# The attention layer's loop over pairs of graphs as straight code, and the split of q one unit behind its projection

**Profile.** How to read it: one execution, slowest core, us unless ns; L and a number is a source line. 1 busy time by engine, 2 the same in 40 slices (tenths; PEclk the granted TensorE clock), 3 DMA queues, 4 the chain that set the end, 5 groups by cost and what they waited for, 6 DMA issues and landing times.

```text
span 3263.9 us, 56684 instructions
## 1 busy us (share of the span) xinstructions
PE 3139.7 (96%) x18528; PEld 1547.4 (47%) x18528; DVE 2656.6 (81%) x5102; ACT 1696.8 (52%) x3155; POOL 1673.7 (51%) x919
## 2 busy tenths in 40 slices
PE   7999999998999999999999799999999999999997
PEld 3444444435555555555555444444444444444442
DVE  5899999997766667666676389999999999999998
ACT  3444454446666666656665345444445454444443
POOL 3566666663333333333333246666666666666665
PEclk9999999999999999999999899999999999999999
DMA  3233323331011001110000323233333333233331
GB/s 122 107 130 129 129 106 123 119 129 43 33 43 55 32 33 33 43 55 32 33 33 31 119 88 130 109 124 129 129 122 124 132 123 130 108 124 129 129 113 68
DMA packets 117814, 303.89 MB, mean 93 GB/s; under 512 B 7008, under 2 KB 91360, under 8 KB 99232
## 3 DMA queue, kind: packets, MB, share of 16 engines
q1 hardware_dynamic: 114464, 296.63, 24.8%
q10 hardware_dynamic: 3200, 5.60, 0.5%
HBM read 250.70 MB, written 51.51 MB: 93 GB/s over the span
## 4 chain that ended last, share of the span: by engine, by line
PE 88%; DVE 5%; issue 3%; ACT 2%; DMA 1%; POOL 0%; DVEq 0%; SPq 0%; ACTq 0%; POOLq 0%
PE bank L534 23%; PE bank L564 15%; PE bank L567 15%; PE bank L672 7%; PE bank L684 5%; PE bank L705 5%; PE bank L693 4%; PE bank L665 4%; PE bank L715 4%; PE bank L589 2%; DVE wts L1132 2%; PE bank L527 2%; PE bank L540 2%; PE bank L544 1%; ACT hb L801 1%
## 5 line engine op out<-in xcount | busy, mean ns | idle before, releaser
L1132 DVE SCALAR_TENSOR_TENSOR wts<-vb,ucol,bank 128x512 f32<-128x512 f32 x2304 | 1528.3, 738 | 109.9 <-PE bank L567 91.5
L534 PE MATMUL bank<-wcat,hnT 128*128 128x384 f32 x2304 | 798.9, 494 | 3.3 <-ACT hnT L797 3.3
L564 PE MATMUL bank<-wts,negm 128*32 128x512 f32 x4608 | 674.6, 597 | 15.9 <-DVE wts L1132 15.7
L567 PE MATMUL bank<-wts,negm 128*3 128x512 f32 x4608 | 669.8, 594 | 0.0
L1461 POOL TENSOR_SCALAR hn<-zb,rinv 128x512 f32<-128x512 f32 x384 | 266.7, 696 | 654.4 <-DVE rinv L1262 384.6
L534 PEld LDWEIGHTS bank<-wcat,hnT 128*128 128x128 f32 x2304 | 420.2, 190 | 368.1 <-issue 82.9
L1270 DVE COPY wts<-bank 128x512 f32<-128x512 f32 x384 | 260.2, 678 | 171.7 <-PE bank L693 171.3
L1385 POOL TENSOR_TENSOR o<-o,rcp 128x1536 f32<-128x1536 f32 x46 | 128.0, 2782 | 485.7 <-ACT o L837 485.7
L991 ACT ACTIVATE zb<-accT,nmax 128x512 f32<-128x512 f32 x384 | 275.8, 718 | 148.7 <-DVE nmax L1254 134.4
L801 ACT ACTIVATE hb<-bank 128x384 f32<-128x384 f32 x192 | 94.4, 491 | 430.4 <-PE bank L534 430.4
L1254 DVE CUSTOM_DVE_ANT_0 accT<-bank,negm 128x512 f32<-128x512 f32 x384 | 263.6, 687 | 66.5 <-PE bank L684 49.2
(11 more groups left out here) (100 smaller groups left out, 4197.4 us busy)
## 6 DMA issues: line engine op xcount, KB each, us to landing
vb<-vd SPq DMA_DIRECT2D x144, 1024.0 KB, 6.6
out<-res SPq DMA_DIRECT2D x64, 768.0 KB, 3.6
xin<-out SPq DMA_DIRECT2D x46, 768.0 KB, 4.9
maskb<-adj_t SPq DMA_DIRECT2D x48, 512.0 KB, 7.2
res<-out SPq DMA_DIRECT2D x16, 768.0 KB, 4.7
xin<-x SPq DMA_DIRECT2D x14, 768.0 KB, 4.6
maskb<-adj SPq DMA_DIRECT2D x16, 256.0 KB, 6.3
wcat<-gat_w ACTq DMA_DIRECT2D x2, 1152.0 KB, 9.1
```

The source lines that it names most:

```text
L534: last = nc.tensor.matmul(bank[:, 0:D], hnT[:, c, n * P:(n + 1) * P], wcat[:, c, cols], start=c == 0, stop=c == KC - 1)
L564: nc.tensor.matmul(acc[32 * q:32 * q + 32, :], vals[:, s, t, Q * g + q, :], wts[:, v % 2, tt, q, :], start=t == 0, stop=t == NT - 1, tile_ ...
L567: last = nc.tensor.matmul(den[32 * q:32 * q + GROUPS, :], dden[:, s, t, Q * g + q, 2 - g:5 - g], wts[:, v % 2, tt, q, :], start=g == 0 and ...
L1132: last = nc.vector.scalar_tensor_tensor(out=wts[:, v % 2, tt, q, :], in0=vb[:, Q * g + q, :], scalar=ucol[:, s, t, Q * g + q:Q * g + q + 1 ...
```

**Timings so far.**

| | before |
|---|---|
| median of 3 runs | 3265.27 us |
| the profiled execution | 3265.67 us, span 3263.9 us |
| PE (TensorE) busy | 3139.7 us, 96% |
| DVE (VectorE) busy | 2656.6 us, 81% |
| ACT (ScalarE) busy | 1696.8 us, 52% |
| POOL (GpSimd) busy | 1673.7 us, 51% |

**Reference program.**

```python
h = relu(layernorm(x)); x = x + gnn0(h, adj)      # 12 heads, gated
h = relu(layernorm(x)); x = x + mha(h, adj)       # the middle layer
h = relu(layernorm(x)); x = x + gnn2(h, adj)
h = relu(layernorm(x)); x = x + gnn3(h, adj)

def mha(h, mask):                                 # x: 16 graphs x 512 nodes x 384
    q, k, v = heads(h @ Wq + bq), heads(h @ Wk + bk), heads(h @ Wv + bv)   # 6 heads of 64
    scores = einsum('bhqd,bhkd->bhqk', q, k) / sqrt(64)
    probs = softmax(scores + where(mask, 0, -9e15))
    return (probs @ v) @ Wf + bf
```

**Modification.** The loop over pairs of graphs of the middle layer (`Fori`) is written out for all engines, so the hardware runs one straight sequence for 16 graphs. The order of work of a unit is kept, but for the split: a q is split one unit behind its projection, a k two units behind, as before. The first graph keeps its own places.

```diff
@@ mha_units
-            for u in range(CUT):
+            for u in range(UNITS):
                 at(0, 0, u, False, True)
                 if between is not None:
                     between(u)
-            with eng.Fori(0, B // 2 - 1) as j:
-                for s in range(2):
-                    i = j * 2 + s
-                    for u in range(CUT, UNITS):
-                        at(i, s, u, True, True)
-                    for u in range(CUT):
-                        at(i + 1, 1 - s, u, True, True)
-            for u in range(CUT, UNITS):
-                at(B - 2, 0, u, True, True)
+            for i in range(1, B - 1):
+                for u in range(UNITS):
+                    at(i, i % 2, u, True, True)
             for u in range(UNITS):
                 at(B - 1, 1, u, True, False)
@@ sync engine
-                with sp.Fori(0, B // 2 - 1) as j:
-                    for s in range(2):
-                        turn(j * 2 + s, s, True)
-                        next_x(j * 2 + s)
+                for i in range(B - 2):
+                    turn(i, i % 2, True)
+                    next_x(i)
@@ scalar engine, between
-                    if u == CUT - 1:
+                    if u == AT_PV - 2:
                         act.wait_ge(res_ready, before)
@@ vector engine, at
-                    if nxt and TASK_AT.get(u - 2) in SPLIT:
-                        split(i + 1, TASK_AT[u - 2])
-                    if prev and TASK_AT.get(u - 2 + UNITS) in SPLIT:
-                        split(i, TASK_AT[u - 2 + UNITS])
-                    if prev and LATE_AT.get(u - 2) in SPLIT:
-                        split(i, LATE_AT[u - 2])
+                    for back, kind in ((1, "q"), (2, "k")):
+                        if nxt and (TASK_AT.get(u - back) in SPLIT and MTASKS[TASK_AT[u - back]][0] == kind):
+                            split(i + 1, TASK_AT[u - back])
+                        if prev and (LATE_AT.get(u - back) in SPLIT and MTASKS[LATE_AT[u - back]][0] == kind):
+                            split(i, LATE_AT[u - back])
```

More of the change, by code:

```diff
@@ L79 @@
 OUT_AT = {6: 0, 7: 1, 8: 2, 9: 3}
-CUT = 11
 AT_X = 16
```

**After the run.** The kernel needs nearly the same time, 0.45% less.

| | before | after |
|---|---|---|
| median | 3265.29 us (6 runs) | 3250.29 us (6 runs, 3248.20 to 3252.13) |
| ratio | | 0.9955, 95% interval 0.9942 to 0.9968 |
| span of the profiled execution | 3263.9 us | 3249.6 us |

The account below looks back on a forecast made before the run. TensorE was taken to bound the middle layer. Removing the loop's turns (11 to 15 us) and moving the split of q (10 to 15) summed to 21 to 30, taken as 25: 3240 us, range 3229 to 3253.

Parts of the forecast that it names:

- TensorE bounds the middle layer, so only its idle time can be won: Middle layer, graph without a loop turn: TensorE busy 66.07 of 67.09 us, so only its standing still can be won.
- The turn costs 1.6 to 2.2 us: Middle layer's loop turn: VectorE's pause delays TensorE's scores; straight code saves this for each of 7, 11 to 15 us.
- The split of q one unit earlier is worth 10 to 15 us: Each graph's v projection waits about 1.0 us for q's split; ending it earlier saves up to 15 us, 10 to 15 kept.
- only part of it return at the split of k: Next v projection: part of the gain may return, as TensorE asks for k's unmoved split about a microsecond sooner.
- Straight code might add a pause in issue to each graph: Counter-case, code brought in for five engines: 15 pauses of 2.37 us cost 36 us, about 3276 us; slower 0.05.
- The sum, 25 us less: Whole kernel: turn and split of q together save 21 to 30 us, taken as 25, giving 3240 us.

**Why the time fell, and by less than forecast.**

The main cause of the 15.0 us is the turn of the hardware loop on VectorE. With the loop written out and the split of q left in place the kernel took 3253.93 us against 3266.25 before, 12.3 us of gain. With only VectorE put back into the loop it took 3264.13 us, and with only VectorE out of it 3250.39. Over the whole middle layer the traces say the same: of the 14.3 us, straight code with the old split has 10.7 and the new split the other 3.6.

- **TensorE bounds the middle layer, so only its idle time can be won: right.** It was busy 66.07 of 67.09 us in a graph without a turn, and in the kernel in which the last of these waits was removed 65.40 of 65.40, at a granted clock of 1.00.
- **The turn costs 1.6 to 2.2 us, through VectorE's pause in issue and the scores that wait for its maximum: right in mechanism and size.** The mean was 1.98 us. The count was one too high: seven runs of the loop's body have six turns, so 11.9 us by the trace, inside the forecast 11 to 15. VectorE pauses 1.91 to 2.48 us at each of the six turns of the three kernels in which it loops, with no engine named as releaser, and straight code shows no such pause there. The Trainium skill, page "Runtime: NRT & Kernel Launch", section "Instruction fetch mechanics", says that instructions are prefetched in sequence only and that a taken branch out of the pages at hand stalls until its target is fetched. The traces agree for VectorE and ScalarE in that both pause at their turns (1.91 to 2.48 and 3.17 to 3.22 us); TensorE did not at its own, and no run here shows that it is the fetch that the two wait for.
- **The split of q one unit earlier is worth 10 to 15 us: wrong.** This is the step that failed. The split is VectorE's second reading of a bank, which sets it free; a projection to v waits for that of q, and the next projection to v for that of k. Moved alone, the split of q gave 3.1 us. The wait for it did go, about 1.0 us in each graph. But the forecast let only part of it return at the split of k, and all of it returned: the next v projection waited 1.37 us in each graph for the split of k and, in straight code, started as late in the graph as without the move (16.37 us after the first context product in both). The split of k ended 8.60 us after the start of k's projection before (1326.99 to 1335.59) and 8.59 us after it in the changed kernel (1316.46 to 1325.05). I had seen that it was not moved, but did not ask what held it. It stood in VectorE's order behind a reciprocal that waits 1.85 us for ScalarE's exponential, and that exponential runs behind the four copies of k (2.77 us). With the split of k put ahead of that reciprocal, the wait vanished, a graph went from 66.9 to 65.4 us and the kernel to 3230.46 us (33.3 us under before on its chip). So the gain forecast for the split and more was there to be had, with the split of k two instructions further ahead in VectorE's order.
- **What the split did bring came from a place that the forecast did not name.** Against straight code with the old split a graph lost 0.25 us (67.17 to 66.92). VectorE came that much earlier to the addition that frees the bank of the first output projection (54.03 against 54.28 us into the graph), and the second output projection no longer waited for it.
- **Straight code might add a pause in issue to each graph: did not happen.** The graphs of the changed kernel are alike to 0.04 us except for the last. Straight code did make a graph about 0.1 us longer (67.17 against 67.08 with the old split), against the 1.98 us of a turn.
- **The sum, 25 us less: too large by 10.** The turn was right to within its range; the miss is the split's term, 10 to 15 us forecast and 3.1 measured alone.

What stays open: why straight code costs that 0.1 us, and how much the fetching of instructions has to do with the pause at a turn. Nor was it tried whether the length of VectorE's pause depends on the store of a graph that runs on the DMA queues at the turn (369 GB/s at 1315.2 us), or where in the graph a turn would be covered.

**What to carry to other kernels.**

A loop's turn costs what the most tightly coupled engine loses by it; before writing the loop out everywhere, look at which engine's pause reaches the bounding engine, since in this case straight code on one engine gave the time of straight code on all (3250.39 against 3250.29 us). When one wait is removed from a chain of waits of the same kind, work out when the next one ends, from the instruction ahead of it in its engine's order, since that was the number that decided here: TensorE just arrived earlier at its next wait, and won 3.1 us instead of 10 to 15. And an instruction whose data is there should not be queued behind one that waits for a longer chain: here that cost 1.5 us in each graph.

**What the runs showed of the hardware.**

- A turn of the loop cost VectorE 1.91 to 2.48 us without issue (18 turns in three kernels) and ScalarE 3.17 to 3.22 us (its six turns with VectorE straight). TensorE showed no pause at its own turns there, and its graphs took 66.78 to 66.82 us with a turn and without.
- The longer pause was the free one: at one turn ScalarE's 3.18 us was covered by three units of slack; VectorE's 2.03 us, at one turn of the kernel in which it alone looped, was not, and 1.53 us of it reached TensorE.
- The start of a v projection behind the split that it waits for: 0.05 to 0.07 us in the three kernels with TensorE in a loop, 0.14 to 0.16 us in three with straight code (14 graphs each).
- A releaser in the profile is an inference: a v projection was put down to a copy on ScalarE when by code and by time it was VectorE's split, ended 0.15 us ahead of it.
